# Cross-attention and FP4 feed-forward: two waits of the attention loop in another order

**Profiler page.** How to read it: one execution, slowest core, us unless ns; L and a number is a source line. 1 busy time by engine, 2 the same in 40 slices (tenths; PEclk the granted TensorE clock), 3 DMA queues, 4 the chain that set the end, 5 groups by cost and what they waited for, 6 DMA issues and landing times. The chain is left out here.

```text
span 1108.1 us, 21230 instructions
## 1 busy us (share of the span) xinstructions
PE 1044.2 (94%) x7196; PEld 883.8 (80%) x7196; DVE 714.0 (64%) x1110; ACT 514.8 (46%) x964; POOL 538.3 (49%) x428
## 2 busy tenths in 40 slices
PE   6987999999999999999999987588999999999996
PEld 5986888888888888888888864467888888888885
DVE  6936757667576576676766751688666666666643
ACT  4532654655656546555565455344333333333321
POOL 3331665665757657566576465254333333333211
PEclk9988999999999999999999986699999999999998
DMA  9576256265372653644726444611111111111000
GB/s 295 184 206 172 79 162 171 68 172 141 107 212 69 174 156 83 169 140 127 194 60 170 97 166 162 203 48 58 57 59 58 57 57 57 57 57 57 29 20 28
DMA packets 93213, 128.49 MB, mean 116 GB/s; under 512 B 13680, under 2 KB 52976, under 8 KB 93168
## 3 DMA queue, kind: packets, MB, share of 16 engines
q1 hardware_dynamic: 93168, 127.90, 39.5%
HBM read 63.53 MB, written 27.23 MB: 82 GB/s over the span
## 5 line engine op out<-in xcount | busy, mean ns | idle before, releaser
L923 DVE TENSOR_REDUCE mx<-max_banks 112x1 f32<-112x752 f32 x256 | 231.8, 935 | 96.2 <-PE max_banks L1003 95.9
L869 ACT ACTIVATE probs<-score_bank 125x448 f32<-125x448 f32 x384 | 203.2, 542 | 82.2 <-PE score_bank L1024 78.7
L780 POOL TENSOR_TENSOR half_sum<-probs 125x448 f32<-125x448 f32 x96 | 110.2, 1148 | 81.2 <-ACT probs L869 80.5
L95 PE MATMUL gu_banks<-w_hi,yT_hi 128*128 128x512 f32 (+1 forms) x336 | 126.2, 376 | 2.3 <-DVE raw_buf L1497 2.3
L97 PE MATMUL gu_banks<-w_hi,yT_lo 128*128 128x512 f32 (+1 forms) x336 | 124.8, 371 | 0.0
L784 POOL TENSOR_TENSOR half_sum<-half_sum,probs 125x448 f32<-125x448 f32 x96 | 110.2, 1148 | 9.1
L147 POOL TENSOR_TENSOR code_h<-raw_buf,ninv_h 128x1408 f32<-128x1408 f32 x14 | 37.8, 2697 | 126.9 <-DVE ninv_h L139 126.9
L95 PE MATMUL side_bank<-ctx_hi,early_w 128*128 128x376 f32 (+1 forms) x256 | 90.2, 352 | 4.0 <-POOL identity L181 4.0
L96 PE MATMUL gu_banks<-early_w,yT_hi 128*128 128x512 f32 x224 | 87.4, 390 | 0.0
L96 PE MATMUL side_bank<-ctx_lo,early_w 128*128 128x376 f32 (+1 forms) x256 | 87.0, 340 | 0.0
L97 PE MATMUL side_bank<-ctx_hi,early_w 128*128 128x376 f32 (+1 forms) x256 | 86.8, 339 | 0.0
(11 more groups left out here) (136 smaller groups left out, 2459.1 us busy)
## 6 DMA issues: line engine op xcount, KB each, us to landing
raw_buf<-ctxT SPq DMA_DIRECT2D x8, 1500.0 KB, 7.5
early_kstack<-kT_hi SPq DMA_DIRECT2D x128, 93.8 KB, 2.2
late_kstack<-kT_hi SPq DMA_DIRECT2D x128, 93.8 KB, 2.2
qstack<-q_s SPq DMA_DIRECT2D x96, 112.0 KB, 2.3
w_s<-w_T SPq DMA_DIRECT2D x33, 256.0 KB, 2.0
wt<-w_items SPq DMA_DIRECT2D x8, 1024.0 KB, 6.3
early_kstack<-kT_lo SPq DMA_DIRECT2D x64, 93.8 KB, 2.2
late_kstack<-kT_lo SPq DMA_DIRECT2D x64, 93.8 KB, 2.2
```

Source lines behind the costliest of these rows:

```text
L95: nc.tensor.matmul(out, w_hi, m_hi, start=start and first, stop=False)
L780: nc.gpsimd.tensor_tensor(two, probs[:, h, 0:2 * SQ], probs[:, h, 2 * SQ:4 * SQ], ALU.add).then_inc(pool_added, 1)
L869: nc.scalar.activation(probs[:, h, 2 * cp * SQ:2 * (cp + 1) * SQ], score_banks[(HALF * h + cp) % 2][0:CH, 0:2 * SQ], ACT.Exp, scale=SCORE_ ...
L923: nc.vector.reduce_max(mx[:, 2 * h + t:2 * h + t + 1], max_banks[0:QT, t, :, 0:KH], AX.XY).then_inc(max_ready, 1)
```

**Timings so far.**

- median of 3 runs: 1108.98 us (1106.66 to 1109.92)
- the profiled execution, its own time: 1109.92 us
- its span in the profile: 1108.1 us
- mean granted clock of TensorE: 0.971 of full speed
- busy: TensorE matmul: 1044.2 us, 94%
- busy: VectorE: 714.0 us, 64%
- busy: ScalarE: 514.8 us, 46%
- busy: GpSimd: 538.3 us, 49%
- the wait of VectorE for TensorE's maxima tiles (256 reductions): 95.9 us

**Task.**

```python
def xattn(q, k, v):                       # q = layernorm(x): 8 x 224 x 512; k = v = context: 8 x 750 x 512
    qh, kh, vh = (proj(q, wq, bq), proj(k, wk, bk), proj(v, wv, bv))     # 16 heads of 32
    scores = jnp.einsum('bhqd,bhkd->bhqk', qh, kh) / jnp.sqrt(jnp.float32(D_K))
    probs = jax.nn.softmax(scores, axis=-1)
    ctx = jnp.einsum('bhqk,bhkd->bhqd', probs, vh)
    return concat(ctx) @ wo.T + bo

def ffn(x):                               # FP4: blockwise quantise and dequantise along the last axis
    h = jax.nn.silu(fp4_linear(x, w_gate)) * fp4_linear(x, w_up)         # 512 -> 1408
    return fp4_linear(h, w_down)                                        # 1408 -> 512

x = x + xattn(layernorm(x), ctx_1024, ctx_1024)
x = x + ffn(layernorm(x))
```

**Modification.** In the queue of transfers, `load_items` of unit 2 moves from behind `stack_m` to ahead of it. On TensorE, the wait for the side bank that the products use, and in unit 0 the wait for all six value tiles, move from behind the two early tiles of maxima to ahead of them.

```diff
@@ the queue of transfers, per unit g @@
                         sp.dma_start(w_s[bass.ds(b * W_BATCH + (k + 1), 1)].rearrange("n p c q -> p (n c) q"),
                                      w_T[:, k % 2]).then_inc(wT_stored[k % 2], 16)
+                    if g == 2 and not last:
+
+                        sp.wait_ge(wT_ready, items_used)
+                        load_items(next_b)
                     if with_k and g == 0:
                         sp.wait_ge(k_split, v[g]["k"])
                         stack_k(gg)
                     if not (last and g == G - 1):
                         sp.wait_ge(mrow_ready, v[g]["m"])
                         stack_m((g + 1) % G)
-                    if g == 2 and not last:
-
-                        sp.wait_ge(wT_ready, items_used)
-                        load_items(next_b)
@@ TensorE, per unit g @@
                     bank = products_bank(g, last)
+                    wait(pe, *left[bank])
+                    if g == 0:
+                        pe.wait_ge(v_ready, b * NCH + NCH)
 
                     def early(n):
...
                     if has_early(g, last):
                         for n in range(EARLY_FIRST):
                             early(n)
-                    wait(pe, *left[bank])
-                    if g == 0:
-                        pe.wait_ge(v_ready, b * NCH + NCH)
                     for c in range(NCH):
```

**Outcome.** The kernel now needs 0.79% more time.

The changed kernel takes 1116.55 us (median of 5 runs, 1113.70 to 1118.43) against 1107.5 us for the kernel before in the same comparison. The ratio is 1.0079, with a 95% interval of 1.0064 to 1.0094: about 9 us more, between 7 and 10.5.

What follows compares the result with a forecast made beforehand. It took TensorE to bound the attention stage; 1109.0 + 4.6 (values) + 1 (rows), less what a later wait absorbs, came to about 1113.8 us. It predicted 1113.5 us, range 1108.8 to 1119.0.

Steps and rivals of the forecast that it cites:

- The level: Whole kernel: the predicted time of 1113.5 us, within 1108.8 to 1119.0, counted from 1109.0 us before the change.
- Where it costs: Attention stage: TensorE is the bound, busy all 75 us of a batch, so holding it up adds almost whole.
- what a later wait absorbs: End of the sum: an amount, not sized separately, taken off 1109.0 + 4.6 + 1 to give about 1113.8 us.
- the bank's wait is free and only unit 0 pays: TensorE's moved wait: costs only in a batch's first unit; in the others the value is long there.
- The size of the wait for the values: Early tiles in each batch's first unit: start at about 417.72, 0.6 us of idle TensorE, 4.6 us over eight batches.
- The size of the wait for the rows: Scores after the moved load: rows may land only with it; 0 to 0.8 us a batch, seven times, likeliest about 1 us.
- nothing waited for what the load used to delay: Transfer queue: nothing waited before for what the load delayed, so removing it there gives nothing back.

**Why the prediction was right in direction and too small by half.**

**The main cause.** Of the extra 9 us, two thirds come from the wait for the six value tiles, which now stands ahead of the two early tiles of maxima in unit 0 of each batch. TensorE, which bounds the attention stage, has nothing left ahead of that wait while ScalarE copies the last value tile, so it loses 0.91 us in each of the six batches of the loop (a step of 1.13 us from the last scores to the tiles where it was 0.22) and 0.69 us in the first and the last. With only TensorE's two waits moved, that for the values and that for the products' side bank, the kernel took 1113.51 us against 1107.1. With only the bank's wait moved it took 1106.05 us, so the other wait, for the values, is what costs.

**The second cause.** The last third comes from the load of 1,024 KB ahead of the rows of maxima. With the load moved alone the kernel took 1110.87 us. The scores of unit 3 then wait for rows of 7 KB that land with the load in front of them.

**The level: in part luck.** The prediction forecast 4.5 us more (1113.5 against 1109.0) where 9 us were measured. Its 1113.5 is only 3 us from the measured 1116.55 because the kernel before took 1107.5 us in the comparison and not 1109.0.

**Where it costs: right.** The prediction said that TensorE is the bound in this stage and that an idle stretch of it reaches the end almost whole. A steady batch with TensorE's waits moved is 73.80 us long where it was 72.86, so all of the 0.91 us passed on to the next batch. The prediction also took 0.8 us off its sum for what a later wait absorbs, and its forecast is 0.3 us below that without a reason; the traces of the batches show no such return.

**That the bank's wait is free and only unit 0 pays: right.** With that wait moved alone the kernel took 1106.05 us. With both waits moved, units 1 to 3 of the loop's batches are as long as before to 0.03 us, but for one that is 0.25 us shorter, as it is with the bank's wait alone.

**The size of the wait for the values: too small.** The prediction let the tiles start at the very end of ScalarE's copy and got 0.6 us a batch, 4.6 us in all. The step grew by 0.91 us in six batches and by 0.69 in two, 6.8 us together. Of each, 0.58 us is the copy, as predicted; the rest, 0.33 us in the loop and 0.10 outside it, was left out. Kernel after, in the loop: the copy ends at 422.13 + 0.60 = 422.73, and then TensorE's sequencer (PEldq) has three more instructions to deal with before its first weight load at 423.05.

```profile
L1011 PEldq FUSED_REGOPS  x1: 37/37/37, 422.8 to 422.8; - x1
L1012 PEldq ALU_OP  x1: 32/32/32, 422.9 to 422.9; - x1
L66 PEldq FUSED_REGOPS  x1: 51/51/51, 423.0 to 423.0; - x1
```

They belong to the tiles' own waits, for the key stack, the queries and the bank of maxima, whose values the loop works out from the batch's number. In the last batch, which stands outside the loop, its numbers fixed, none of them stands there:

```profile
645.02 0.60 ACT L893 ACTIVATE v_sb<-side_bank 125x512 f32<-125x512 f32 x1 [0.82 <-PE side_bank L97]
645.68 0.45 PEld L1003 LDWEIGHTS max_banks<-late_kstack,qstack 96*112 96x112 f32 x3 [0.67 <-ACT v_sb L893]
```

The weight load follows the copy's end, 645.62, by 0.06 us. In the kernel before, the one of L1011 ran at 414.9, over 2 us ahead of the tiles, while TensorE still worked on other matmuls. So the moved wait held up not only the tiles but also the work of TensorE's sequencer on the waits behind it, which is the greater part of what the prediction left out. This is read from the rows; no kernel tested it by itself. The Trainium skill, "Perfetto Trace Analysis", section "Summary: the profiler window per engine type", says of the rows of ScalarE that they leave out the propagation of the semaphore. The trace agrees that some time lies between the rows, 0.06 us here.

**The size of the wait for the rows: too small.** The prediction took 0 to 0.8 us a batch and settled on 1 us in all. The run with the load alone lost 3.0 us from the first batch to the last, 0.43 us a batch. The price for a batch was inside its bounds on average; the likeliest sum was taken near their lower end, for two reasons. One was that the load's data leaves the engines before its landing is told. The other was that TensorE would be later and so give the rows more time. The second fails by the timeline. The maxima are turned within TensorE's own order, so when TensorE is later the rows are as well: the transfer from `row_hi` is issued 2.85 us ahead of the unit's sums both before (446.66 and 449.51) and after (452.60 and 455.45). A delay of the engine that makes the input gives its consumer, the same engine, no slack. The first fails too: where TensorE waited for the rows, its scores began, in the changed kernel, between 0.3 us before and 0.5 us after the load's landing was told, so the rows were not there well ahead of it. With half of the load ahead of the rows and half behind them, the half in front landed in 3.7 to 4.0 us, the kernel took 1107.62 us, and no wait was left.

**That nothing waited for what the load used to delay: right.** No time came back there: with the load moved alone, all units but unit 3 are as long as before to 0.03 us up to the last batch.

**The reading that would mislead.** The two profiled spans differ by 7.1 us, and it looks as if 3 us of loss were given back behind the attention loop. They were not. From the sums of the last batch's unit 1 to the end, the kernel before took 1108.1 - 652.91 = 455.2 us in its profiled execution, the changed one 452.3, but the kernel with only the bank's wait moved, whose batches are those of before to 0.04 us, took 452.3 as well, and so did the two with the load moved, whole or by half. (With TensorE's two waits moved it was 451.0.) The two traces of equal batches differ at 660 to 670 us, the kernel before first (span of the window, busy us and number of instructions by engine, then the granted clock of TensorE, DMA share, GB/s):

```profile
660.00:670.00 10.00, 9.79 (x85) 6.96 (x83) 2.14 (x3) 4.02 (x9) 6.25 (x6) 0.56 0.27 72
```

```profile
660.00:670.00 10.00, 8.25 (x92) 5.68 (x90) 2.05 (x3) 5.83 (x14) 6.93 (x7) 0.96 0.36 104
```

The clock granted to TensorE was 0.56 of full speed there in the one, most of it at the lower of its two levels (1.2 GHz), and 0.96 in the other, nearly all of it at 2.4 GHz. From 650 to 660 us TensorE had been busy for 7.4 us in both. The unit of that stretch, from sums to sums, took 669.19 - 652.91 = 16.28 us in the kernel before and 666.92 - 653.11 = 13.81 in the other: most of the 3 us. The cause of the small rest stays open. So the profiled execution of before is longer by some 3 us that do not come from the change. The batches counted up to there are free of it, and the median of the timed runs does not hang on one execution.

**What to carry to other kernels.**

Work that does not need a result belongs ahead of the wait for it: on the engine that bounds the stage, two small tiles between the wait and the products covered a copy of another engine, and with the wait in front of them the rest of the copy shows. The engine's other waits behind the moved one are held up with it, and in a loop whose counts are computed they cost time of their own: here the loss was 0.91 us in the loop and 0.69 outside it, for a copy with 0.58 us to go. So look at the sequencer's rows too, and price such a wait from start to start in the trace (last instruction ahead of it to first behind it); the wait that the view names, 0.75 us, is less than the 0.91 us lost.

In a queue that issues in order, put a small transfer that something needs soon ahead of a large one that nobody waits for; or cut the large one, as its bytes in front decide.

To find small differences, count the length of a loop's batches in both traces, and do not subtract the spans.

**What the runs showed of the hardware.**

- Rows of 7 KB, issued 1.04 us behind a load of 1,024 KB on the same queue, were there when the load was: in the seven batches the load landed at 159.3, 235.1, 308.9, 383.0, 458.1, 531.6 and 605.8 us (issue and landing time added), and the scores that need the rows began at 160.0, 234.8, 308.7, 383.4, 457.9, 531.9 and 606.3, from 0.3 us before it to 0.5 us after it in all but the first, where TensorE came later anyway. Where the load landed in 6.5 us and TensorE was ready, the wait was 0.65 us; with 512 KB in front there was none. The Trainium skill, "DMA: Bandwidth & Descriptors", section "Queues, rings and completion order", says that each DMA engine takes the descriptors of a ring in order, and that the write to the semaphore lands only after all earlier writes of that engine. The trace agrees in the main: no scores that waited for the rows began more than 0.3 us ahead of the load's landing.
- The landing time of one and the same load, in the same place of seven batches, was 5.5 to 6.7 us, and the wait behind it ran from nothing to 0.83 us. The longest wait did not follow the slowest load but one of 6.1 us, so the landing alone does not set it.
- The last batch's drop of the granted clock came at another time in executions whose program was almost the same: in the same 10 us it was 0.56 in one and 0.96 in the other, and the unit that ran there took 16.28 and 13.81 us.
- TensorE's weight load started 0.06 us behind the end of the copy that it waited for in the last batch, and 0.32 us behind it in the loop, where three instructions of its sequencer, 0.1 us apart, stand between.
